# Attention with a ring of probability columns, re-spaced projection pieces and single weight loads

## The edit

The four probability buffers of 2048 columns become one ring of 9216 columns, in which each tile takes only its own width; the small per-tile buffers and the transposes' semaphores go from four to eight. The projection pieces stand in other slots. In a slot, the first piece of a group comes behind the value piece instead of ahead of it. Value pieces of the last block of a head begin a step later and take four steps; those of the other blocks get other spots. VectorE does rotary products ahead of the scaling. The activations of the next stage are loaded at steps 235 to 254 instead of 241 to 256, each quarter as its last reader is through; the first weights of that stage come at steps 246 to 258 instead of 242 to 251. The projection weights of a head are loaded one tensor at a time at tiles 4 to 7 instead of at tiles 1 and 2.

```diff
     e.dma_start(wuv0, t.wuv[0, :, :]).then_inc(t.wuv_in[0], 16)
 
 
-HEAD_FILL = {0: ("pe0", 0, 4), 1: ("pe0", 4, 12), 3: ("pe1", 0, 4), 4: ("pe1", 4, 12),
-             6: ("q0", 0, 4), 7: ("q0", 4, 8), 8: ("q0", 8, 12), 10: ("k0", 0, 4),
-             11: ("q1", 0, 4), 12: ("q1", 4, 12), 13: ("k1", 0, 4), 14: ("q2", 0, 8), 15: ("q2", 8, 12),
-             16: ("k2", 0, 4), 17: ("v0", 0, 8), 18: ("q3", 0, 8), 19: ("q3", 8, 12), 20: ("k3", 0, 4),
-             21: ("v1", 0, 8), 22: ("v2", 0, 8), 23: ("v3", 0, 8)}
+HEAD_FILL = {0: ("pe0", 0, 4), 1: ("pe0", 4, 12), 3: ("k0", 0, 4), 4: ("pe1", 0, 4), 5: ("pe1", 4, 12),
+             7: ("q0", 0, 4), 8: ("q0", 4, 12), 9: ("v0", 0, 8), 10: ("q1", 0, 4), 11: ("q1", 4, 12),
+             12: ("k1", 0, 4), 13: ("q2", 0, 4), 14: ("q2", 4, 12), 15: ("k2", 0, 4), 16: ("q3", 0, 4),
+             17: ("q3", 4, 12), 18: ("k3", 0, 4), 19: ("v1", 0, 8), 20: ("v2", 0, 8), 22: ("v3", 0, 8)}
+ACT_AT = (235, 236, 237, 238, 239, 240, 242, 244, 246, 248, 249, 250, 251, 252, 253, 254)
+W_AT = (246, 250, 254, 258)
 NS = 256
-TAIL = 7
+TAIL = 9
+P_COLS = 9216
 
 
 def parts_of(n):
...
 
 def cols(n, p):
     return 1024 * p, min(1024 * (p + 1), (n % 16 + 1) * 128)
+
+
+def place_tiles():
+
+    start, first_of, live, at = [], {}, [], 0
+    for n in range(NS):
+        w = (n % 16 + 1) * 128
+        if at + w > P_COLS:
+            at = 0
+        first_of[n] = [m for m in live if start[m] < at + w and at < start[m] + (m % 16 + 1) * 128]
+        live = [m for m in live if m not in first_of[n]] + [n]
+        start.append(at)
+        at += w
+    return start, first_of
 
 
 def normalise_parts():
...
     at = {}
     for b in range(NS // 4):
         nk = 4 * (b % 4) + 4
-        spots = [(n, p) for n in range(4 * b + 7, 4 * b + 11) for p in range(parts_of(n))][:-1]
+        steps = (range(4 * b + 8, 4 * b + 11), range(4 * b + 7, 4 * b + 11), range(4 * b + 7, 4 * b + 11),
+                 range(4 * b + 8, 4 * b + 12))[b % 4]
+        spots = [(n, p) for n in steps for p in range(parts_of(n))]
+        spots = (spots[1:-1], spots[:-1], spots, spots)[b % 4]
         for k, spot in enumerate(spots):
             at[spot] = (b, nk * k // len(spots), nk * (k + 1) // len(spots))
     return at
...
                 e.dma_start_transpose(
                     pT[(m // 4) % 2][:, :].rearrange("p (a c) -> p a c", c=512)[:, 0:m % 16 + 1,
                                                                                (m % 4) * 128:(m % 4 + 1) * 128],
-                    P[m % 4][:, 0:w]).then_inc(pT_in[m % 4], 16)
-            if 241 <= n < 257:
-                c0 = (n - 241) * 1024
-                if n == 241:
-                    e.wait_ge(fill_mm, len(groups))
+                    P[:, p_start[m]:p_start[m] + w]).then_inc(pT_in[m % 8], 16)
+            if n in ACT_AT:
+                k = ACT_AT.index(n)
+                c0 = k * 1024
+                if k % 6 == 0:
+                    e.wait_ge(fill_mm, fill_no["q", 15, k // 6] + 1)
                 e.dma_start(t.qaT[:, c0:c0 + 1024], t.xnt_scr[0, :, c0:c0 + 1024]).then_inc(t.act_in, 16)
-            if n % 4 == 3 and n >= 11:
-                b = (n - 11) // 4
+            if n % 4 == 0 and n >= 12:
+                b = (n - 12) // 4
                 h, blk = b // 4, b % 4
                 c0 = h * 1024 + (blk % 2) * 512
                 e.wait_ge(pv_done, b + 1)
...
         e.wait_ge(o_out[1], 16 * 32)
 
     def gpsimd(e):
-        def load_head(h):
+        def load_wqn(h):
             e.dma_start(wqn[h % 2], t.wqn[h, :, :]).then_inc(wqn_in[h % 2], 16)
+
+        def load_wuk(h):
             e.dma_start(wuk[h % 2], t.wuk[h, :, :]).then_inc(wuk_in[h % 2], 16)
 
-        def load_pair(p):
+        def load_wqp(p):
             e.dma_start(wqp[p % 2], t.wqp[p, :, :]).then_inc(wqp_in[p % 2], 16)
+
+        def load_wuv(p):
             e.dma_start(wuv[p % 2], t.wuv[p, :, :]).then_inc(wuv_in[p % 2], 16)
 
         def rope_add(g):
...
                 g, a, z = fill_at[n, p]
                 if g[0] == "pe" and z == 12:
                     rope_add(g)
-            if p == 0 and n in (242, 245, 248, 251):
-                k = (n - 242) // 3
+            if p == 0 and n in W_AT:
+                k = W_AT.index(n)
                 e.wait_ge(fill_mm, len(groups))
                 e.dma_start(early_chunk(t, k), t.wgu[k // 2, k % 2, :, :]).then_inc(t.w_in[k], 16)
-            if i == 1 and h + 2 < 16 and n < NS:
-                e.wait_ge(fill_mm, max(fill_no["q", h, 3], fill_no["k", h, 3]) + 1)
-                load_head(h + 2)
-            if i == 2 and h % 2 == 0 and h // 2 + 2 < 8 and n < NS:
-                e.wait_ge(fill_mm, max(fill_no["pe", h // 2, 3], fill_no["v", h // 2, 7]) + 1)
-                load_pair(h // 2 + 2)
+            if p == 0 and h + 2 < 16 and i == 4:
+                e.wait_ge(fill_mm, fill_no["q", h, 3] + 1)
+                load_wqn(h + 2)
+            if p == 0 and h + 2 < 16 and i == 5:
+                e.wait_ge(fill_mm, fill_no["k", h, 3] + 1)
+                load_wuk(h + 2)
+            if p == 0 and h % 2 == 0 and h // 2 + 2 < 8 and i == 6:
+                e.wait_ge(fill_mm, fill_no["pe", h // 2, 3] + 1)
+                load_wqp(h // 2 + 2)
+            if p == 0 and h % 2 == 0 and h // 2 + 2 < 8 and i == 7:
+                e.wait_ge(fill_mm, fill_no["v", h // 2, 7] + 1)
+                load_wuv(h // 2 + 2)
         for i in range(2):
             e.wait_ge(wqn_in[i], 16 * 8)
             e.wait_ge(wuk_in[i], 16 * 8)
...
         def values(b, a, z):
             h, blk = b // 4, b % 4
             if a == 0:
-                for i in range(4):
-                    e.wait_ge(pT_in[i], 16 * (b + 1))
+                for m in range(4 * b, 4 * b + 4):
+                    e.wait_ge(pT_in[m % 8], 16 * (m // 8 + 1))
                 wait_filled(e, ("v", h // 2, 2 * blk + 1))
                 if b > 0:
                     e.wait_ge(pv_done, b)
...
         for n, p in slots:
             if n < NS:
                 scores(n, p)
-            if (n, p) in fill_at:
-                fill(*fill_at[n, p])
+            g, a, z = fill_at.get((n, p), (None, 0, 0))
+            if a > 0:
+                fill(g, a, z)
             if (n, p) in pv_at and pv_at[n, p][1] < pv_at[n, p][2]:
                 values(*pv_at[n, p])
+            if g is not None and a == 0:
+                fill(g, a, z)
 
     def vector(e):
         def rope_mul(g):
...
         for n, p in slots:
             if n < NS:
                 maximum(n, p)
-            for m, c in norm_at.get((n, p), []):
-                normalise(m, c)
             if (n, p) in fill_at:
                 g, a, z = fill_at[n, p]
                 if g[0] == "pe" and z == 12:
                     rope_mul(g)
+            for m, c in norm_at.get((n, p), []):
+                normalise(m, c)
 
     def scalar(e):
         def copy_out(g):
...
             i, q = n % 16, before[n] + p
             k0, k1 = cols(n, p)
             e.wait_ge(bias_done, q + 1)
-            if p == 0 and n >= 4:
-                e.wait_ge(pT_in[n % 4], 16 * (n // 4))
-            e.activation(P[n % 4][:, k0:k1], SC[q % 3][:, 0:k1 - k0], AF.Exp, bias=ebias[n % 4][:, p:p + 1],
-                         scale=t.smr[:, i:i + 1], accum_out=sums[n % 4][:, p:p + 1]).then_inc(exp_done, 1)
+            if p == 0:
+                if n >= 8:
+                    e.wait_ge(part_done, n - 7)
+                for m in p_after[n]:
+                    e.wait_ge(pT_in[m % 8], 16 * (m // 8 + 1))
+            e.activation(P[:, p_start[n] + k0:p_start[n] + k1], SC[q % 3][:, 0:k1 - k0], AF.Exp, bias=ebias[n % 8][:, p:p + 1],
+                         scale=t.smr[:, i:i + 1], accum_out=sums[n % 8][:, p:p + 1]).then_inc(exp_done, 1)
             if p == 1:
-                e.activation(corr[n % 4][:, :], ebias[n % 4][:, 0:1], AF.Exp, bias=ebias[n % 4][:, 1:2],
+                e.activation(corr[n % 8][:, :], ebias[n % 8][:, 0:1], AF.Exp, bias=ebias[n % 8][:, 1:2],
                              scale=-1.0).then_inc(corr_done, 1)
 
         def put_out(b):
```

More of the change, by code:

```diff
@@ L542, in stage_attention @@
     V = [sb(f"v{i}", [128, 16 * 256], BF16) for i in range(2)]
-    P = [sb(f"p{i}", [128, S], BF16) for i in range(4)]
+    P = sb("p", [128, P_COLS], BF16)
     pT = [sb(f"pT{i}", [128, 16 * 512], BF16) for i in range(2)]
@@ L553, in stage_attention @@
     mx = [sb(f"mx{i}", [128, 2], F32) for i in range(2)]
-    ebias = [sb(f"ebias{i}", [128, 2], F32) for i in range(4)]
-    sums = [sb(f"sums{i}", [128, 2], F32) for i in range(4)]
-    corr = [sb(f"corr{i}", [128, 1], F32) for i in range(4)]
+    ebias = [sb(f"ebias{i}", [128, 2], F32) for i in range(8)]
+    sums = [sb(f"sums{i}", [128, 2], F32) for i in range(8)]
+    corr = [sb(f"corr{i}", [128, 1], F32) for i in range(8)]
     tot = sb("tot", [128, 1], F32)
@@ L571, in stage_attention @@
     pn_done = t.sem("t_pn")
-    pT_in = [t.sem(f"t_pT_in{i}") for i in range(4)]
```

(26 more changed lines are left out.)

## What the kernel has to compute

```python
xn = layernorm(x)                                   # x: 8 x 2048 x 2048, one sequence per core
q = (rmsnorm(xn @ w_q_a) @ w_q_b)                   # 16 heads: 128 plain + 64 rotary columns
ckv, k_pe = rmsnorm(xn @ w_kv_a[:, :512]), rope(xn @ w_kv_a[:, 512:])
scores = (q_nope @ (ckv @ w_uk).T + rope(q_pe) @ k_pe.T) * 192 ** -0.5
attn = softmax(causal(scores))                      # per head, 2048 x 2048
y = (attn @ (ckv @ w_uv)) @ w_o
ffn = (silu(xn @ w_gate.T) * (xn @ w_up.T)) @ w_down.T   # inner width 8192
out = x + y + ffn
```

## Where the time went without the edit

| what | value |
|---|---|
| measured time, median of 3 | 4100.45 us (4100.36 to 4819.52) |
| profiled execution, its own time | 4103.75 us |
| its span on the slowest core | 4102.0 us |
| TensorE busy | 3926.4 us (96%) |
| VectorE, ScalarE, GpSimd busy | 919.4, 813.5, 609.6 us |
| DMA moved | 403.54 MB, mean 98 GB/s |
| first matmul of the feed-forward stage | 1222.22 us |

### Its profile

How to read it: one execution, slowest core, us unless ns; L and a number is a source line. 1 busy time by engine, 2 the same in 40 slices (tenths; PEclk the granted TensorE clock), 3 DMA queues, 4 the chain that set the end, 5 groups by cost and what they waited for, 6 DMA issues and landing times.

```text
span 4102.0 us, 51582 instructions; the slowest of 8 cores (4082.4 to 4102.0 us)
## 1 busy us (share of the span) xinstructions
PE 3926.4 (96%) x18792; PEld 1815.5 (44%) x18792; DVE 919.4 (22%) x1747; ACT 813.5 (20%) x1581; POOL 609.6 (15%) x1234
## 2 busy tenths in 40 slices
PE   7998889888859999999999999999999999999999
PEld 3444444444424444444444444444444444444444
DVE  3315676766641111011100000011100111000000
ACT  3434666666640000000000000000000000000000
POOL 3332333333220000000000000000000000000000
PEclk9999999999989999999999999999999999999999
DMA  9324565555574444444464676644444444666764
GB/s 221 94 68 84 110 109 106 109 109 104 102 154 72 78 77 74 80 72 80 74 139 85 111 118 114 121 76 77 78 73 82 72 79 75 133 107 113 117 102 84
DMA packets 399334, 403.54 MB, mean 98 GB/s; under 512 B 298864, under 2 KB 317424, under 8 KB 396400
## 3 DMA queue, kind: packets, MB, share of 16 engines
q0 software_dynamic: 69552, 240.74, 36.5%
q1 hardware_dynamic: 329536, 159.51, 16.4%
HBM read 536.03 MB, written 33.55 MB: 139 GB/s over the span
## 4 chain that ended last, share of the span: by engine, by line
PE 70%; DVE 0%; issue 0%; DVEq 0%
PE pb L992 43%; PE pb L1014 27%; DVE xo L1045 0%; DVEq L1044 0%; DVEq L1043 0%
## 5 line engine op out<-in xcount | busy, mean ns | idle before, releaser
L992 PE MATMUL pb<-qaT 128*128 128x512 bf16 x5440 | 1184.0, 380 | 3.1 <-PEq L880 3.1
L992 PEld LDWEIGHTS pb<-qaT 128*128 128x128 bf16 x5440 | 532.9, 98 | 647.1 <-issue 7.2
L1014 PE MATMUL pb<-qaT,h_sb 128*128 128x512 bf16 x2816 | 611.7, 379 | 0.0
L992 PE MATMUL pb<-qaT,w 128*128 128x512 bf16 x2752 | 601.0, 379 | 0.0
L1029 ACT ACTIVATE sil<-pb 128x512 f32<-128x512 f32 x256 | 152.8, 597 | 2160.3 <-PE pb L992 2160.3
L1040 DVE TENSOR_TENSOR h_sb<-sil,pb 128x512 bf16<-128x512 f32 x256 | 176.0, 687 | 1608.6 <-PE pb L992 1608.6
L853 ACT ACTIVATE p<-sc,ebias,smr 128x1024 bf16<-128x1024 f32 (+7 forms) x384 | 367.5, 958 | 285.6 <-DVE ebias L814 172.5
L1014 PEld LDWEIGHTS pb<-qaT,h_sb 128*128 128x128 bf16 x2816 | 275.6, 98 | 332.2
L992 PEld LDWEIGHTS pb<-qaT,w 128*128 128x128 bf16 x2752 | 269.3, 98 | 324.7
L808 DVE TENSOR_REDUCE mx<-sc 128x1 f32<-128x1024 f32 (+7 forms) x384 | 349.6, 910 | 150.3 <-PE sc L754 122.8
L1045 DVE TENSOR_TENSOR xo<-pb,xo 128x512 f32<-128x512 f32 x64 | 44.3, 692 | 1060.9 <-PE pb L1014 1060.9
(11 more groups left out here) (120 smaller groups left out, 2194.9 us busy)
## 6 DMA issues: line engine op xcount, KB each, us to landing
qaT<-wgu POOLq DMA_DIRECT2D x170, 512.0 KB, 6.4
qaT<-wdn POOLq DMA_DIRECT2D x88, 512.0 KB, 7.5
w<-wgu POOLq DMA_DIRECT2D x86, 512.0 KB, 6.4
w<-wdn POOLq DMA_DIRECT2D x40, 512.0 KB, 7.5
x_t<-x SPq DMA_DIRECT2D x16, 1024.0 KB, 11.1
xo<-x SPq DMA_DIRECT2D x64, 256.0 KB, 5.9
out<-xo SPq DMA_DIRECT2D x64, 256.0 KB, 6.9
qaT<-wo POOLq DMA_DIRECT2D x20, 512.0 KB, 6.3
```

The source lines that it names most:

```text
L992: mm = e.matmul(PS[2 * s + kind][:, :], w_sb[w % NW][:, ec * 128:(ec + 1) * 128], act_sb[:, ec * 1024 + half * 512:ec * 1024 + half * 512 ...
L1014: mm = e.matmul(PS[tt][:, :], src[:, k * 1024 + tt * 128:k * 1024 + (tt + 1) * 128], w_sb[w % NW][:, q * 512:(q + 1) * 512], start=(c == 0 ...
```

## Measured

The edit cost 0.59% of the run time.

The changed kernel is a little slower: the ratio to the kernel before is 1.0059, with a 95% interval of 1.0037 to 1.0082, so about 24 us more than 4100.4 us. The profiled execution took 4123.34 us (span 4121.8 us on its slowest core). The median of its four timed executions, 4252.08 us, is no measure of the change, since in two of them one die was slowed down and the time with it; the other two and one more lie between 4118.31 and 4126.91 us.

What follows compares the result with a forecast made beforehand. The prediction took TensorE, with gaps, to set the time in attention, the only stage acted on. Its terms 28 + 14 + 16 + 4 made 62 us off 4100, so 4038 us, between 4003 and 4078 us.

Steps and rivals of the forecast that it cites:

- TensorE's gaps decide in attention: Attention stage, to about 1222 of 4102 us: TensorE sets the time, busy 88.6 of 100 us; only its gaps can be won.
- 28 us won at the projection bank: Single projection bank: TensorE waits about 41 us for rotary products and copies of the group before; 28 us counted as won.
- 14 us won at transposes and buffers: Attention body: 17 us of transpose waits and 15.1 us of scores held up by the exponential buffer; 14 of 32 won.
- the late wait brings 16 us in the last head and 4 us of clock: Last head: 16 of 35.7 us of transpose waits after 1100 us won by moved loads, plus 4 us for higher clock.
- The way named for a slower outcome: Later last value block queues transposes on SyncE, spread loads contend: 2 us lost in each of 16 heads, 17 won; 4115 us.

## Afterwards

### Why the prediction was wrong

The forecast was 4038 us, 62 us faster, with a range of 4003 to 4078 us. The kernel became about 24 us slower.

**The main cause.** VectorE makes the rotary products ahead of scaling older probabilities. At the start of each head the scaling that has to wait is that of the previous head's last tile, and TensorE needs this tile's transpose next. With that order alone put back, the changed kernel took 4084.14 us, a ratio of 0.9958 to the kernel before instead of 1.0059: about 41 us. From the start of the last tile's scores to the landing of its transpose it took 14.4 us instead of 16.6 (14.5 before the change). The gap ahead of the value piece that reads it fell from 4.7 to 1.1 us, and a head from 56.3 to 52.7 us.

A late tile costs thrice: the rotary products ahead of it (2.1 us, and 0.4 us waiting for their input), a scaling that runs beside GpSimd's addition (its second part takes 1.49 us on average over heads 1 to 13, and 0.48 us in the kernel before and with the order put back), and matmuls at half clock around the wait. Over heads 1 to 13 (mean of eight cores) TensorE idled 97.6 us and had the lower clock for 67.0 us; with the order put back it was 67.3 and 22.6 us. On the second cost, the Trainium skill (SBUF — State Buffer, Who interferes with whom) says that a `tensor_scalar` in a two-port mode and a GpSimd instruction exclude each other, the later one blocked until the first is done. The trace agrees: in head 6 the second part of the scaling began 0.3 us behind the start of the 1.50 us addition and ended 0.3 us behind its end.

**Step: TensorE's gaps decide in attention.** Right, and its clock decides beside them. Attention ended 24 us later and the kernel became 24 us slower.

**Step: 28 us won at the projection bank.** Right in size only with the order that lost more elsewhere. On core 0 from 350 to 1100 us the waits for rotary products and copies fell from 49.6 us (19.8, 12.9, 11.3 and 5.6) to 22.0 (11.7, 6.2 and 4.1). With the order put back they are 43.5 us, so the order brings 21.4 us and the new places 6. The step priced the order at the bank only and did not ask what stands behind the moved instructions on the same engine. That is the step that failed.

**Step: 14 us won at transposes and buffers.** Wrong in sign. The wait of scores for exponentials did go from 12.7 us to none there, but the wait for transposes rose from 17.9 to 55.5 us. With the order put back the two are 1.1 and 5.4 us, 24 us less than before, more than was counted on. The value pieces' new places have a share in this (below); no run isolates that of the ring of probability columns.

**Step: the late wait brings 16 us in the last head and 4 us of clock.** Too large. Head 15 and what follows it went from 72.8 to 68.4 us, 4.4 us won: 9.5 us up to the last tile, 5.1 us given back after it, where the busy share of DMA is 0.93. With four weight loads put back at their old steps the latter stretch fell to 22.6 us, the former rose to 46.1 us, and attention ended 1.5 us sooner, within the kernel's own spread. The time at the lower clock fell here from 32.8 to 27.3 us (mean of eight cores), which is at most 3 us of work, while in the heads ahead it rose. With the order on VectorE put back nothing is won here: 73.8 us.

**What was left out.** TensorE waits for ScalarE to copy the value bank out: 26 times, 19.5 us, where core 0 had no such wait, and 26.0 us with the order put back. Of the 19.5 us, 13.4 lie at the first value piece in a head's last tile. Between it and the last piece of the block ahead TensorE had two projection pieces of eight products each to do before, beside scores; in the changed kernel it has one. This term was put at nothing. With the smaller gain at the bank and none in the last head, it is where the remaining 46 us between the forecast and 4084.14 us are to be looked for; their shares were not measured one by one.

**The way named for a slower outcome.** It put the trouble in the right place, the transposes around a head's last block, but blamed the later value step and transposes queued up behind it on SyncE. SyncE's wait for a block's last value product fell instead, from 25.3 to 5.6 us (core 0, 500 to 1000 us). With the value pieces put back in their old steps the changed kernel took 4169.28 us, so their new places, the later step among them, save some 45 us. The later step hides a late tile; it does not make one. That this way's 4115 us lies close to the measured time is luck.

### What to carry to other kernels

When an instruction is moved ahead of another on an in-order engine, price the one that now stands behind it: follow its result to the engine that sets the time, at the one step of the cycle where it is needed soonest, here the border between two heads. A total of waits by engine does not show this step; times from the border do. And give one edit of a bundle its own run: here one order of two calls turned a gain of about 17 us into a loss of 24. Waits that stand one behind the other on an engine are not separate gains either: with both the value pieces and the order of VectorE put back, TensorE reached the transpose sooner and waited there, and the kernel took 4130.71 us.

### What the runs showed of the hardware

The second of a tile's two scalings on VectorE, 128x1024 bf16 elements each, took 1.49 us instead of 0.48 us when GpSimd added 128x512 elements at the same time, in each of heads 1 to 13 on eight cores.

In the kernel before with VectorE's new order alone, a transpose of 128x2048 elements that was issued 0.4 us behind a head's first weight load landed 8.6 us after its issue on average where two loads were sent, and 18.0 us where four were (7.6 to 9.9 and 11.8 to 22.4 us), instead of 3.8 us without that order.

In the changed kernel one wait of 4.1 to 5.1 us in each of heads 1 to 13 came with a fall of the granted clock to 1.2 GHz every time (104 of 104, from 2.1 us ahead of the wait's end to 1.2 us behind it). In the kernel before, waits of 0.9 to 3.5 us at that piece came with one in 52 of 104.
